# ScalarE's eight counts of a graph step in one block or in four pairs

## What was changed

The eight counts of a step are no longer issued in one call at the step's end. A helper `some_counts(piece)` issues two of them, and it is called in four places: behind `aggT`, behind `rb`, and twice in a row behind the SiLU group. Owners, their order and the semaphore stay the same.

```diff
         COUNTED_BEFORE, COUNT_STEPS = 16, 14
+        COUNT_PIECES = 4
...
             def step(i, p):
                 q = 1 - p
+
+                def some_counts(piece):
+                    if isinstance(i, int) and 0 <= i < COUNT_STEPS:
+                        each = (P - COUNTED_BEFORE) // COUNT_STEPS
+                        first = COUNTED_BEFORE + i * each
+                        count_above(first + each * piece // COUNT_PIECES, first + each * (piece + 1) // COUNT_PIECES)
+
...
                     nc.scalar.activation(aggT[:, p, :], ps_A, ACT.Identity).then_inc(s["aggT_ready"], 1)
+                some_counts(0)
                 if on(i, 2):
...
                     nc.scalar.activation(rb[:, :], ps_R, ACT.Identity).then_inc(s["rb_ready"], 1)
+                some_counts(1)
                 if on(i, 4):
...
                     last.then_inc(s["s_ready"], 1)
-                if isinstance(i, int) and 0 <= i < COUNT_STEPS:
-                    each = (P - COUNTED_BEFORE) // COUNT_STEPS
-                    count_above(COUNTED_BEFORE + i * each, COUNTED_BEFORE + (i + 1) * each)
+                some_counts(2)
+                some_counts(3)
```

## The program it belongs to

```python
x = x + gnn(layernorm(x), adj, ...)
    # agg = epsilon * x + adj @ x ;  h = agg @ W1 + b1
    # h = silu(h * rsqrt(mean(h*h) + eps) * rms_w) ;  out = h @ W2 + b2
x = x + ffn(layernorm(x), ..., edge_index)
    # h = x @ W_gat ; per edge: e = leaky_relu(a_src[src] + a_dst[dst])
    # softmax of e over the edges of one dst, weighted sum of h[src] per dst
    # layernorm, mean over heads -> scores; the best 2 of 4 experts, softmax
    # out = sum over experts of gate * (gelu(x @ We1 + be1) @ We2 + be2)
```

## The kernel as it stood

| | us |
|---|---|
| time, median of 3 runs | 1152.58 (1148.36 to 1153.88) |
| the profiled execution | 1152.78 |
| its span, first to last instruction | 1151.0 |
| busy: TensorE, weight loads, VectorE | 802.5, 688.4, 905.2 |
| busy: ScalarE, GpSimd | 440.0, 611.7 |

### Profiler output for the unedited kernel

The page is one execution under the profiler, slowest core; times in us unless marked ns, Lnnn a source line. Parts: engine busy times, 40 slices in busy tenths (PEclk is TensorE's granted clock), DMA queues, the critical chain, the costliest instruction groups (busy, mean ns, idle before and its releaser), DMA issues. The chain is left out here.

```text
span 1151.0 us, 17715 instructions
## 1 busy us (share of the span) xinstructions
PE 802.5 (70%) x5180; PEld 688.4 (60%) x5180; DVE 905.2 (79%) x3070; ACT 440.0 (38%) x1069; POOL 611.7 (53%) x553
## 2 busy tenths in 40 slices
PE   0004888989999988969999999999996415041130
PEld 0003777878888977848888888888884404040030
DVE  7999787867888877997999501888887578989877
ACT  1008788884455544525555553000001212120303
POOL 2000000006777760077777777888887778888004
PEclk9999888888999988979999999555555555555555
DMA  8000011112222112112222300000000012425001
GB/s 251 2 0 28 24 32 43 31 44 48 56 48 63 30 9 27 74 47 65 83 65 83 100 10 9 7 6 7 6 7 9 10 49 82 156 59 178 19 22 37
DMA packets 73043, 55.45 MB, mean 48 GB/s; under 512 B 32534, under 2 KB 65689, under 8 KB 72988
## 3 DMA queue, kind: packets, MB, share of 16 engines
q1 hardware_dynamic: 56140, 48.72, 13.4%
q0 software_dynamic: 16384, 5.54, 5.3%
q10 hardware_dynamic: 464, 0.59, 0.2%
HBM read 36.65 MB, written 17.76 MB: 47 GB/s over the span
## 5 line engine op out<-in xcount | busy, mean ns | idle before, releaser
L554 POOL DMA_INDIRECT sb_arena<-table,sb_arena x384 | 463.7, 1208 | 169.5 <-issue 116.7
L538 POOL DMA_INDIRECT sb_late<-lists,sb_window_at x128 | 127.9, 999 | 297.6 <-DMA lists<-sb_arena 255.9
L729 PE MATMUL ps_four<-sb_late 128*128 128x64 bf16 x1232 | 159.8, 301 | 3.7 <-DVE sb_late L1307 0.3
L1305 DVE TENSOR_TENSOR sb_late<-sb_far_lo,sb_iota_lo 128x1792 bf16<-128x1792 bf16 x88 | 96.1, 1092 | 84.0 <-PE ps_four L729 81.0
L729 PEld LDWEIGHTS ps_four<-sb_late 128*128 128x128 bf16 x1232 | 141.8, 143 | 21.5 <-DVE sb_late L1307 18.3
L702 PE MATMUL ps_four<-sb_we,sb_arena 128*128 128x128 f32 x1024 | 131.9, 282 | 0.0
L702 PEld LDWEIGHTS ps_four<-sb_we,sb_arena 128*128 128x128 f32 x1024 | 119.7, 192 | 14.7 <-issue 14.7
L694 PE MATMUL ps_H<-sb_x2nT,sb_we 128*128 (+1 forms) x512 | 124.7, 388 | 0.0
L887 ACT ACTIVATE sb_arena<-ps_H,sb_be_c 128x256 f32<-128x256 f32 x256 | 107.0, 470 | 30.7 <-PE ps_H L694 28.7
L694 PEld LDWEIGHTS ps_H<-sb_x2nT,sb_we 128*128 128x128 f32 x512 | 95.2, 196 | 11.0
L820 ACT ACTIVATE sb_arena<-sb_arena,sb_owner_mid 128x368 f32<-128x368 f32 x128 | 76.8, 600 | 53.4 <-DVE sb_arena L1048 49.8
(11 more groups left out here) (247 smaller groups left out, 1422.5 us busy)
## 6 DMA issues: line engine op xcount, KB each, us to landing
outputs<-sb_arena SPq DMA_DIRECT2D x24, 512.0 KB, 2.7
sb_arena<-outputs SPq DMA_DIRECT2D x12, 1024.0 KB, 6.3
sb_arena<-in_adj SPq DMA_DIRECT2D x32, 256.0 KB
sb_arena<-table,sb_arena POOLq DMA_INDIRECT x384, 2.8
sb_x2nT<-in_L_ffn_edge_index SPq DMA_DIRECT2D x8, 512.0 KB, 7.6
sb_xs<-in_x SPq DMA_DIRECT2D x32, 128.0 KB, 2.2
out_x<-sb_xs SPq DMA_DIRECT2D x16, 256.0 KB, 2.6
sb_late<-lists,sb_window_at POOLq DMA_INDIRECT x128
```

The lines of the kernel that those rows point to most:

```text
L538: pool.indirect_dma_start(bk.bitcast(i32)[:, p * WINDOW:(p + 1) * WINDOW], None, lists, bass.IndirectOffsetOnAxis(ap=window_at[:, p:p + 1] ...
L554: pool.indirect_dma_start(rows[:, g, c, o, :], None, table[0:M, :], bass.IndirectOffsetOnAxis(ap=idxT[:, at:at + 1], axis=0), bounds_check ...
L729: last = nc.tensor.matmul(ps_F, hot_lo[k][:, :, c], hot_hi[k][:, :, c], start=(first and c == 0), stop=(end and c == FB - 1))
L1305: V.tensor_tensor(hot_lo[k], far_lo[:, bass.ds(b * FB, FB)].unsqueeze(1).to_broadcast([P, P, FB]), iota_lo[:, :, :], ALU.is_equal)
```

## On the chip

The edit saved 1.0% of the run time.

| | before | after |
|---|---|---|
| time, median | 1151.72 us (4 runs, 1148.36 to 1153.88) | 1138.3 us (4 runs, 1135.3 to 1142.93) |
| ratio | | 0.9897, 95% interval 0.9863 to 0.9931 |
| span of the profiled execution | 1151.0 | 1136.7 |
| SiLU of step 2 to SiLU of step 14 | 120.60 to 260.87: 140.27 | 122.40 to 245.72: 123.32 |
| first window read | 263.70 | 248.55 |

The pairs make the kernel 1.03% faster, 13.4 us by the medians and 14.3 us by the two profiled spans. Forecast were 1136.5 us and a range of 1129 to 1146. A mean step of the 12 is 10.28 us; forecast were 10.26 us.

What follows compares the result with a forecast made beforehand. Taken as bound: a ring of engine waits in 12 counting steps, 140.27 us. After: 12 x 10.26 + 0.9 = 124.0, 16.3 less, carried in full: 1152.8 - 16.3 = 1136.5 us, range 1129 to 1146.

Steps and rivals of the forecast that it cites:

- What bounds the step: Counting steps: engines wait for each other in a ring, 11.69 us a step; ScalarE waits 1.18 us for `uu` before SiLU.
- The floors: Shortest counting step by engine: ScalarE 9.77 us without any wait, VectorE 9.72, TensorE 8.15 at its full clock.
- L621's wait for x2nT: TensorE, behind the second pair of counts: could lose 0.43 us a step, 0 to 5.2 us in all; taken as 0.
- The clock: TensorE in counting steps: low stretches go on; fast steps of 9.8 us alternate with slower ones averaging 10.72, mean 10.26.
- B: Rival: TensorE's clock holds in the counting steps; 118.5 us for the stretch, 21.8 less, 1131.0 us; chance 0.20.
- D: Rival: every counting step is paced by TensorE at 11.47 us; 1.7 us less in all, 1151 us; chance 0.08.
- E: Rival: the clock stays low in every counting step, 12.45 us each; 10.0 us more, 1163 us; chance 0.06.
- The sum: SiLU of step 2 to SiLU of step 14: 140.27 us before, 124.0 after, 16.3 us less.
- The table load ahead of the first SiLU: Step 2 on ScalarE: the load of 1.28 us, until now run while VectorE made `uu`, costs 0.9 us once.
- the end hang on the gathers: Behind the graph stage: the row gathers start earlier by the whole gain, so 16.3 us carry to the end in full.

Runs made afterwards that it cites:

- e3: Kernel before with only one pair of counts moved, to between `rb` and the x2nT copies, six counts left behind the SiLU; 1138.45 us, ratio 0.9892.
- e5: Kernel before with 44 counts ahead of the steps instead of 16, so six counts in one block per step; 1151.76 us, ratio 0.9988.
- e8: Changed kernel with 72 counts ahead of the steps, so one count in each of the four places; 1165.23 us, ratio 1.0107.
- e4: Changed kernel with an unread 80-column matmul filling TensorE's wait for x2nT in steps 5 to 14; 1135.91 us, ratio 0.986.
- e9: Changed kernel with sums of squares 32 columns wide and an unread 80-column matmul in TensorE's wait for x2nT; 1123.66 us, ratio 0.9751.
- e10: Kernel before, eight counts in one block, with sums of squares 32 columns wide instead of one; 1146.54 us, ratio 0.9946.
- e1: Changed kernel with the pair of counts behind `rb` moved behind the x2nT copies, ahead of the SiLU; 1132.52 us, ratio 0.9836.
- e7: Changed kernel with the pair behind `rb` moved behind the x2nT copies and sums of squares 32 columns wide; 1126.5 us, ratio 0.9773.
- e6: Changed kernel with sums of squares written as 32 equal columns instead of one; 1128.88 us, ratio 0.9788.

## Review

### Why the prediction was right, step by step

**What bounds the step.** Right: a ring through ScalarE's wait for `uu`. e3 shows that pair 1 opens it, and e5 that ScalarE's work and wait set its length. That pair 0 is worth nothing once pair 1 is in, the prediction did not say.

**The floors.** Both were a little too long. ScalarE's was 9.77 us, from a block of eight counts; without any wait it takes 9.50 to 9.52. A run of four counts is 2.78 us (216.66 to 219.44) and pair 1 is 1.32 us (213.22 to 214.54), so with pair 0 taken like pair 1 eight counts are 2.78 + 2 x 1.32 = 5.42 us, 0.26 less than the block of 5.68. VectorE's was 9.72 and is 9.52 (e8).

**L621's wait for x2nT, taken at 0.** This term was mis-sized. It was bounded by 0 and 0.43 us a step; measured are 0.2 us in each of nine steps, 1.7 us in all, a third of the upper bound of 5.2. The reason given for 0, that TensorE has idle time to spare in a fast step, holds only where the clock is full: in a step of 10.22 us, with a low stretch, TensorE has none.

**The clock.** The mean was right and the composition was not. Forecast were six steps of 9.8 us, three of 9.97 and three of 11.47. Measured are three of 9.50 to 9.52, three of 10.80, 11.44 and 11.24, and six of 10.21 to 10.22: fast steps a little faster, and falls in three steps of four, most of them short. The forecast supposed that a fall follows idle time of TensorE and that less idle time makes falls no more frequent. That step failed: with 2.67 us of idle time in the stretch instead of 14.10 the clock falls nine times in the 12 steps after, seven times before, and e4 has falls in each step with 0.03 us of idle time in 11.00. That the mean came out within 0.02 us is luck: three more steps with a fall than forecast, against fast steps and steps with a long fall that are 0.3 us shorter. Rivals B (the clock holds) and D and E (every step at 11.5 us or worse) did not occur; e9 comes near to B. The Trainium skill ("TensorE: Matmul & The Clock Gate", section "A second HAM failure mode: psum-queue depth-cycling"), which was weighed in the prediction for D and E, speaks of frequent short idle times that make the clock swing. The swing is in the trace after, in three steps of four, in most of them behind 0.20 us of idle time; but it is also there when that time is filled (e4), and mostly not there with waits of 0.26 and 0.34 us behind wide sums (e9).

**The sum.** Forecast were 16.3 us less from 120.60 to the SiLU of step 14; measured are 260.87 - 245.72 = 15.15. The table load ahead of the first SiLU is uncovered as forecast, 0.9 us. Another 0.9 us at the same place was not forecast: the SiLU of step 2 is at 122.40, 1.8 us later than before, since the squares of that step wait 1.38 us for `h`, against 0.34 before. This is no price of the new order. Up to there the counts stand in the same order in either kernel, but the clock is at 0.50 from 110.6 us on in the profiled execution after and from 111.5 in that of before; and e10, which has the order of before (and wide sums), starts its 12 steps 2 us later than before, too. From the window read to the end 0.85 us more are lost, so the span is 14.3 us shorter. The prediction let the end hang on the gathers, and they came 14.6 to 17.1 us earlier; VectorE's operations, 14.7 and 14.4 us earlier, moved with the end, 14.3. Why they lost part of the 15.15 us no run tells; the distances of the narrow kernels above differ by as much.

**What stays open.** Two things precede falls here: waits of TensorE of about 0.8 us and more (e1, e7, e10), though not each of them, and the sums of one column with hardly any wait or none (e4, and the steps of 9.8 us without counts). With wide sums the short wait at L623 is followed by falls in the second half of the stretch (e6) and in e9, with a matmul ahead of it, only rarely. Why the clock holds in most of the first six steps of e6 and in none of the later ones, no run tells.

### What to carry to other kernels

When engines form a ring, look for the one wait that stands in every step with the same length (here 1.18 us before the SiLU): work of that engine which nobody waits for, of about that length, belongs right ahead of it, and moving more of it elsewhere brought nothing more here. Then read what the freed engines do: TensorE, which had slack at its full clock, became the bound at its lower one, so cost it at both. And try the order in which the filler stands behind what other engines wait for: it was worth 5.8 us more here for the move of one line.

### What the runs showed of the hardware

TensorE's clock fell to 0.50 in steps in which TensorE was busy for 10.97 of 11.00 us (e4), and in the kernel before within 119.00 us in which it was busy for 119.00. Widening 16 fp32 matmuls from one column to 32 changed their time from 1.84 to 1.87 us and the clock of the counting stretch from 0.82 to 0.88, and took away the three steps of 9.8 us among those of 8.1 to 8.4 without counts, where the clock rose from 0.97 (0.96 in the kernel before) to 1.00; on the kernel before that edit alone is worth 5.6 us, 0.5%.
